# Softmax attention over 32 heads: four per-batch pipelines replaced by one pipeline of 32 slots, with all projections ahead of it

### What does this kernel compute?

```python
x = x + attn_b(_layernorm(x), Wq, bq, Wk, bk, Wv, bv, Wo, bo)

def attn_b(h, Wq, bq, Wk, bk, Wv, bv, Wo, bo):      # h: (4, 512, 256), 32 heads, dh = 8
    q, k, v = (split_heads(h @ W.T + b) for W, b in ((Wq, bq), (Wk, bk), (Wv, bv)))
    q, k = rope(q), rope(k)                          # two rotations, merged into one table in the kernel
    scores = einsum('bhqd,bhkd->bhqk', q, k) / sqrt(dh)
    weights = softmax(where(causal, scores, -inf))
    return merge_heads(einsum('bhqk,bhkd->bhqd', weights, v)) @ Wo.T + bo
```

### Which lines change?

All 16 token tiles (NT) are normalised, transposed, projected and rotated first; the results of all batches stay in SBUF (`qk_roped`, `v`). The bias of q, k and v is now added by a matmul with rows of ones, and ScalarE copies v out of PSUM, where VectorE added the bias before. Then 32 slots (NG) follow without a break, G running over batches and groups. The output projections of the first 12 tiles are in the last slot, those of the last 4 behind it, together with the normalised transposes of the first batch for the expert layer that follows. Within a slot the order of steps moves: the q stack from step 8 to 3, the k stack from 10 to 11, the output transposes from 5 to 7, the read of q from 9 to 4, the normalisation from 8 to 10, and the scores of a step all stand ahead of its keys. The loads of the next stage's weights are issued last instead of first.

```diff
-    STACK_AT, SCORE_STEPS, NEG_AT, OUT_AT, LAST_AT = [8, 10], 12, 14, 5, 1
+    NT = NB * BT
+    NG = NB * NHG
+    STACK_AT, READ_Q_AT, READ_K_AT = [3, 11], 4, 14
+    LAST_AT, OUT_AT, NORMALISE_AT = 1, 7, 10
+    SCORE_STEPS, NEG_AT = 12, 14
     STACK_FIRST = [4, 11]
...
+        def slots(engine, slot):
+            for G in range(3):
+                slot(G, G % 2)
+            with engine.Fori(0, (NG - 6) // 2) as t:
                 for p in range(2):
-                    slot(b, 2 * t + p + 1, 1 - p)
-            for g in range(NHG - 3, NHG - 1):
-                slot(b, g, g % 2)
-            slot(b, NHG - 1, (NHG - 1) % 2, norm=True)
...
+            def qkv(b, i):
+                n = b * BT + i
+                if i == 0:
+                    pe.wait_ge(xT_done, b + 1)
+                if n == 0:
+                    pe.wait_ge(w_loaded, 16)
+                    pe.wait_ge(bias_set, 1)
+                if n >= NPB:
+                    pe.wait_ge(rope_a, n - NPB + 1)
+                x = xT[b % 2]
+                for k in range(KD):
+                    nc.tensor.matmul(p_ps[n % NPB][:, :], x[:, k, i * P:(i + 1) * P], w[:, k, 0:2 * D],
+                                     start=(k == 0), stop=False)
+                nc.tensor.matmul(p_ps[n % NPB][:, :], ones[:, :], bias_rows[:, 0:2 * D], start=False, stop=True)\
+                    .then_inc(qk_ps, 1)
+                if n >= 2 * NSB and n % 2 == 0:
+                    pe.wait_ge(v_read, n // 2 - NSB + 1)
+                bank = s_ps[n // 2 % NSB][:, (n % 2) * D:(n % 2 + 1) * D]
+                for k in range(KD):
+                    nc.tensor.matmul(bank, x[:, k, i * P:(i + 1) * P], w[:, k, 2 * D:3 * D],
+                                     start=(k == 0), stop=False)
+                nc.tensor.matmul(bank, ones[:, :], bias_rows[:, 2 * D:3 * D], start=False, stop=True).then_inc(v_ps, 1)
...
-                first, last = at(g, 0), at(g, NHG - 1)
-                for u in range(NU):
-                    ahead = range(-(-NU * u // SCORE_STEPS), min(NU, -(-NU * (u + 1) // SCORE_STEPS)))
-                    if last or not ahead:
-                        keys(b, g, par, u)
-                        mask_keys(u)
-                    for n, a in enumerate([] if last else ahead):
-                        score(b, g + 1, 1 - par, a)
-                        if n == 0:
-                            keys(b, g, par, u)
-                            mask_keys(u)
-                    if u == LAST_AT and not first:
-                        weigh(b, g - 1, 1 - par, BT - 1)
-                    if u == OUT_AT and not first:
-                        out_tokens(b, g - 1)
-                    if not last and not at(g, NHG - 2) and u in STACK_AT:
-                        stack(b, g + 2, par, STACK_AT.index(u))
-                    if u % HG == HG - 1 and u > HG:
-                        weigh(b, g, par, u // HG - 1)
...
+            def slot(G, par):
+                first, last = at(G, 0), at(G, NG - 1)
+                stacking = not last and not at(G, NG - 2)
...
+                    if not last:
+                        for a in range(-(-NU * u // SCORE_STEPS), min(NU, -(-NU * (u + 1) // SCORE_STEPS))):
+                            score(G + 1, 1 - par, a)
+                    keys(G, par, u)
+                    if u == LAST_AT and not first:
+                        weigh(G - 1, 1 - par, BT - 1)
+                    if u == OUT_AT and not first:
+                        out_tokens(G - 1)
+                    if stacking and u in STACK_AT:
+                        stack(G + 2, par, STACK_AT.index(u))
+                    if u % HG == HG - 1 and u > HG:
+                        weigh(G, par, u // HG - 1)
+                    if u == NEG_AT and not last:
+                        neg(G + 1, 1 - par)
+                    if last and 2 <= u < NT - BT + 3:
+                        if u < NT - BT + 2:
+                            features(u - 2)
+                        if u > 2:
+                            project_out(u - 3)
+            transpose_x(0)
+            for n in range(NT):
+                qkv(n // BT, n % BT)
+                if n % BT == 1 and n // BT + 1 < NB:
+                    transpose_x(n // BT + 1)
+            pe.wait_ge(xT_done, NB)
+            pe.wait_ge(rope_a, NT)
+            pe.wait_ge(v_read, NT // 2)
+            pe.wait_ge(consts, 4)
+            stack(0, 0, 0)
+            stack(0, 0, 1)
+            for u in range(NU):
+                score(0, 0, u)
+                if u in STACK_FIRST:
+                    stack(1, 1, STACK_FIRST.index(u))
+            neg(0, 0)
+            pe.wait_ge(k_stacked, 2)
+            slots(pe, slot)
+            weigh(NG - 1, (NG - 1) % 2, BT - 1)
+            out_tokens(NG - 1)
+            features(NT - BT)
+            for n in range(NT - BT, NT):
+                if n + 1 < NT:
+                    features(n + 1)
+                project_out(n)
+                if n == NT - BT:
+                    transpose_x(NB)
...
+            def rope(n):
+                i, r = n % BT, n % 2
+                if n >= 2:
+                    dve.wait_ge(rope_done, n - 1)
+                dve.wait_ge(qk_ps, n + 1)
+                for s in range(2):
+                    q4 = p_ps[n % NPB][:, s * D:(s + 1) * D].rearrange("p (h d) -> p h d", d=BD)
+                    a4, b4 = (t[:, r, s, :].rearrange("p (h d) -> p h d", d=BD) for t in (t1, t2))
+                    nc.vector.tensor_tensor(a4, q4, cos[:, i, s, :].unsqueeze(1).to_broadcast([P, BH, BD]), ALU.mult)
+                    nc.vector.tensor_tensor(b4[:, :, 0:H2], q4[:, :, H2:BD],
+                                            sin[:, i, s, 0:H2].unsqueeze(1).to_broadcast([P, BH, H2]), ALU.mult)
+                    last = nc.vector.tensor_tensor(b4[:, :, H2:BD], q4[:, :, 0:H2],
+                                                   sin[:, i, s, H2:BD].unsqueeze(1).to_broadcast([P, BH, H2]), ALU.mult)
+                last.then_inc(rope_a, 1)
+            def read_k(G, par):
...
-                    if u == NORMALISE_AT and not at(g, 0) and not at(g, 1):
-                        normalise(b, g - 2)
+                    if at(G, 0) and u == STACK_FIRST[1]:
+                        read_k(1, 1)
+                    if u == NORMALISE_AT and not at(G, 0) and not at(G, 1):
+                        normalise(G - 2)
+                    if u == READ_K_AT and not at(G, 0) and not at(G, NG - 1):
+                        read_k(G + 1, 1 - par)
...
+            def slot(G, par):
+                if not at(G, NG - 1):
+                    maxima(G + 1, 1 - par)
+                    return
+                for n in range(NT - BT):
+                    if n == OUT_AT - 3:
+                        normalise(G - 1)
+                    residual(n)
+                dve.wait_ge(added, BT)
+                ln_stats(0)
+                ln_variance(0, 1, NB)
...
+                rope(n)
+                if n % BT == BT - 1 and n // BT + 2 < NB:
+                    ln_normalise(n // BT + 2)
+            nc.vector.tensor_copy(maskb[:, :], maskf[:, 1, :]).then_inc(consts, 1)
+            nc.vector.tensor_copy(identb[:, :], c.ident[:, :]).then_inc(consts, 1)
+            nc.vector.tensor_copy(identr[:, :], c.ident[:, :]).then_inc(consts, 1)
...
+            def read_x(b):
+                act.wait_ge(xT_ps, b + 1)
+                if 2 <= b < NB:
+                    act.wait_ge(v_ps, (b - 1) * BT)
+                for k in range(KD):
+                    last = nc.scalar.activation(xT[b % 2][:, k, :], x_banks(b)[k][:, :], ACT.Copy)
+                last.then_inc(xT_done, 1)
+            def read_v(j):
+                b, i = j // 2, j % 2 * 2
+                act.wait_ge(v_ps, 2 * j + 2)
+                for half in range(2):
+                    last = nc.scalar.activation(
+                        v[:, b * NHG:(b + 1) * NHG, i + half, :],
+                        s_ps[j % NSB][:, half * D:(half + 1) * D].rearrange("p (g d) -> p g d", g=NHG), ACT.Copy)
```

More of the change, by code:

```diff
@@ L1648, in _, with softmax_attention @@
                 place_soft(q)
[L1653 removed]
+def softmax_attention(nc, c):
     VC = 32
@@ L1730, in softmax_attention, with at, k_bank, x_banks @@
         block = ctx.enter_context(nc.Block())
-        def groups(engine, slot, b):
-            slot(b, 0, 0)
-            with engine.Fori(0, NHG // 2 - 2) as t:
+        def slots(engine, slot):
+            for G in range(3):
+                slot(G, G % 2)
+            with engine.Fori(0, (NG - 6) // 2) as t:
                 for p in range(2):
-                    slot(b, 2 * t + p + 1, 1 - p)
-            for g in range(NHG - 3, NHG - 1):
-                slot(b, g, g % 2)
-            slot(b, NHG - 1, (NHG - 1) % 2, norm=True)
[L1743 to L1763, removed]
+                    slot(2 * t + p + 3, 1 - p)
+            for G in range(NG - 3, NG):
+                slot(G, G % 2)
+        def at(G, n):
```

(289 more changed lines are left out.)

284 lines of the change are left out of this document (91 added, 193 removed).

### Where does the old version spend its time?

The page is one execution under the profiler, slowest core; times in us unless marked ns, Lnnn a source line. Parts: engine busy times, 40 slices in busy tenths (PEclk is TensorE's granted clock), DMA queues, the critical chain, the costliest instruction groups (busy, mean ns, idle before and its releaser), DMA issues. The chain is left out here.

```text
span 2166.6 us, 32189 instructions
## 1 busy us (share of the span) xinstructions
PE 1956.8 (90%) x10832; PEld 1443.4 (67%) x10832; DVE 1314.2 (61%) x3112; ACT 870.7 (40%) x1517; POOL 301.8 (14%) x394
## 2 busy tenths in 40 slices
PE   6999999999799999999779979789798899999998
PEld 3666666666477888888545545455455777888887
DVE  4666666666485555555556566566565666555554
ACT  2333333333264443343225435345256554343332
POOL 1222212222000000100211111110210000100100
PEclk9999999999999999999869889989799899999999
DMA  9300000000216331311111011011010144223111
GB/s 342 105 1 1 1 0 0 0 1 1 67 50 151 84 94 46 99 41 48 63 26 33 11 34 31 14 34 26 18 33 20 52 88 135 76 66 94 46 51 53
DMA packets 66232, 115.68 MB, mean 53 GB/s; under 512 B 14264, under 2 KB 30776, under 8 KB 65720
## 3 DMA queue, kind: packets, MB, share of 16 engines
q1 hardware_dynamic: 66104, 114.05, 19.0%
HBM read 83.15 MB, written 24.04 MB: 49 GB/s over the span
## 5 line engine op out<-in xcount | busy, mean ns | idle before, releaser
L2099 DVE CUSTOM_DVE_ANT_0 b_ps_scores<-b_ps_scores,b_mask_wide 128x384 f32<-128x384 f32 (+3 forms) x512 | 245.7, 510 | 141.6 <-PE b_ps_scores L1854 138.4
L2244 ACT ACTIVATE b_exp<-b_ps_by_keys 128x256 f32<-128x256 f32 (+3 forms) x512 | 209.7, 441 | 166.0 <-PE b_ps_by_keys L1892 162.9
L1854 PE MATMUL b_ps_scores<-b_k_stack,b_q_stack_one 128*128 128x384 f32 (+3 forms) x512 | 190.5, 422 | 34.4 <-DMA b_q_stack_one<-b_q_stack 31.5
L1888 PE MATMUL b_ps_by_keys<-b_q_stack_neg,b_k_stack_one 128*128 128x256 f32 (+3 forms) x512 | 182.8, 376 | 14.4 <-ACT b_exp L2244 11.5
L1634 POOL CAST f_low_rank_stack<-f_soft_stack 64x1024 fp32r<-64x1024 f32 x64 | 71.2, 1112 | 804.7 <-PE f_ps_up L1116 666.7
L536 POOL TENSOR_TENSOR a_roped<-a_roped,a_rope_sin 128x512 f32<-128x512 f32 x80 | 123.8, 1547 | 414.2 <-DVE a_rope_sin L435 414.2
L1503 ACT ACTIVATE f_hidden_high<-f_gated 128x512 fp32r<-128x512 f32 (+1 forms) x120 | 75.8, 632 | 245.8 <-PE f_ps_down_low L1141 123.2
L1854 PEld LDWEIGHTS b_ps_scores<-b_k_stack,b_q_stack_one 128*128 128x128 f32 x512 | 103.1, 222 | 85.9 <-issue 42.5
L307 PE MATMUL a_ps_proj<-xT,a_w_qkv 128*128 128x512 f32 x320 | 154.2, 605 | 4.9 <-DVE a_rope_sin L435 4.7
L1503 ACT ACTIVATE f_low_rank_stack<-xT 64x1024 fp32r<-64x1024 f32 x128 | 135.0, 1055 | 54.6 <-DVE xT L1331 53.0
L1297 DVE TENSOR_TENSOR f_hidden_low<-f_gated,f_hidden_high 128x512 fp32r<-128x512 f32 (+1 forms) x120 | 82.7, 689 | 109.4 <-ACT f_hidden_high L1503 108.8
(11 more groups left out here) (252 smaller groups left out, 4702.6 us busy)
## 6 DMA issues: line engine op xcount, KB each, us to landing
f_scalar_rows<-scalars SPq DMA_DIRECT2D x64, 256.0 KB
soft_rows<-f_softT SPq DMA_DIRECT2D x8, 1024.0 KB, 7.1
f_soft_rows<-soft_rows SPq DMA_DIRECT2D x32, 256.0 KB, 3.2
b_k_stack_one<-b_k_stack SPq DMA_DIRECT2D x128, 64.0 KB, 2.0
f_scalar_rows<-scalars SPq DMA_DIRECT2D x64, 96.0 KB, 2.5
b_q_stack_one<-b_q_stack SPq DMA_DIRECT2D x128, 48.0 KB
w_copy<-in_w1p SPq DMA_DIRECT2D x1, 4800.0 KB, 27.0
e_first_layer<-in_w SPq DMA_DIRECT2D x1, 3840.0 KB, 38.8
```

The lines of the kernel that those rows point to most:

```text
L1854: nc.tensor.matmul(s_ps[u % NSB][:, 0:N], qz[:, par, h, qi * P:(qi + 1) * P], ks[:, par, 0:N], start=True, stop=True).then_inc(scored, 1)
L1888: nc.tensor.matmul(bank[:, 0:N], kz[:, par, h, kj * P:(kj + 1) * P], qn[:, par, kj * P:S], start=True, stop=False, skip_group_check=True)
L2099: nc.vector.tensor_tensor_reduce(bank, bank, mask_s[:, S - (qi + 1) * P:S], -1.0, 3e38, ALU.add, ALU.min, nmax[:, qi, h:h + 1]).then_inc(m ...
L2244: nc.scalar.activation(ex[:, kj % 2, h, 0:S - kj * P], p_ps[u % NPB][:, 0:S - kj * P], ACT.Exp)\
```

### How fast was the old version?

| what | value |
| --- | --- |
| median of the runs | 2160.41 us |
| profiled execution: its own time, its span | 2168.39 us, 2166.6 us |
| TensorE busy, whole span | 1956.8 us (90%) |
| VectorE, ScalarE, GpSimd busy | 1314.2 us (61%), 870.7 us (40%), 301.8 us (14%) |
| scores (L1854), TensorE idle before them | 34.4 us, of which 31.5 us ended by the DMA of `q_stack_one` |
| keys (L1888), TensorE idle before them | 14.4 us, of which 11.5 us ended by the exponentials |
| exponentials (L2244), ScalarE idle before them | 166.0 us, of which 162.9 us ended by the keys' mask matmul |

### Faster or slower?

The edit saved 1.1% of the run time.

| | before | after |
| --- | --- | --- |
| median of the runs | 2162.15 us (4 runs, 2160.15 to 2172.83) | 2140.03 us (4 runs, 2133.62 to 2145.19) |
| span of the profiled execution | 2166.6 us | 2139.1 us |
| TensorE busy | 1956.8 us | 1947.9 us |
| mean granted clock | 0.951 | 0.966 |

The ratio is 0.9886 with a 95% interval of 0.9843 to 0.9929: faster by about 1.1%, 22 us in the medians and 27.5 us between the two profiled spans. The forecast was 2087 us, 75 us less than before, with a range of 2066 to 2112 us; the measured time lies 53 us above the forecast, outside the range.

A forecast was written before the change was run, and what follows sets the result against it. TensorE was taken to set the pace in the slots, with the pipeline draining between batches. 124 - 38 - 15 - 2 + 8 = 77 us gained, less 3 us for the stall, gave 2087 us, range 2066 to 2112.

The forecast's parts named there:

- a new stall of about 1.4 us a slot: Before the q transposes, moved to step 3: TensorE waits about 1.4 us a slot for GpSimd's split, behind the v copy.
- the earlier read gives back most of that: Within a slot: scores no longer wait for the q DMA and VectorE catches up, leaving 0.1 us lost over 30 slots.
- The three borders: Between batches of the softmax attention: the pipeline drains and fills once in place of four times, gaining 3 x 41.5 = 124 us.
- the longer first slots: At the start of a batch: the two longer first slots occur once in place of four times, 8 us gained.
- the 12 projections ahead: Ahead of the first slot: twelve more token tiles are projected, about 3.1 us of TensorE each, adding 38 us.
- the last slot: Twelve output projections, about 1.4 us each, move into this slot, which has no scores of a next group: 15 us added.
- the tail: Behind the last slot, up to the expert layer: said to gain 2 us, entered in the sum as minus 2.
- The strongest way to slower: In the slots: nothing absorbs the stall, later steps wait 3 us more each, 93 us lost, about 2176 us; slower: chance 0.03.

### Why the forecast of 2087 us was wrong

**The main cause.** The change moved the transposes of the stacked q from step 8 of a slot to step 3. GpSimd's split of q and k into high and low halves, which they read, was not done by then, because it stood behind a copy of v that waits for the slot's step 1. TensorE stood idle for 1.4 us or 1.7 us in turn, and in every second slot its granted clock then fell to 0.50 for about 3.4 us. The slots became 15.37 us long in the mean where 13.3 had been forecast (13.2 and 0.1 for the stall). With the split put ahead of the copy of v, and TensorE's order untouched, they were 12.85 us and the kernel took 2070.36 us: the late split took back some 70 us of what the pipeline gains (2068.1 against 2139.1 us in the spans).

**The step that failed.** The forecast saw this stall and sized its idle time nearly right ("a new stall of about 1.4 us a slot", measured 1.57 in the mean), but held that "the earlier read gives back most of that", and took 0.1 us a slot, 3 us in all, from no row. What the slots measured, in four kernels:

| kernel | mean of 29 slots |
| --- | --- |
| old order of steps in the new pipeline | 13.48 us |
| new order, split put ahead of the copy of v | 12.85 us |
| new order, late split, stall filled with unused matmuls | 14.61 us |
| the change as it is, stall idle | 15.37 us |

So the new order gives back 0.63 us, half of the 1.3 assumed. The stall costs 1.76 us (14.61 - 12.85), a little more than its idle time; its slots at full clock are 14.4 us with and without the filler. The clock costs 0.76 us more (15.37 - 14.61), a term that the sum did not have at all, though before the change the stretch between two batches, in which TensorE waited, had shown a granted clock of 0.70. The cost over the old order is 1.9 us a slot in place of 0.1.

The Trainium skill, in TensorE: Matmul & The Clock Gate, section "HAM oscillation — how this bites in real kernels", describes a loop in which the wait for data in each turn brings the clock down again, so that the cost is paid in every turn and not once. This trace agrees in kind, with a granted clock of 0.94 over each 60 us of the slots after the change (0.92 in the first), and 1.00 once the idle time was gone or filled. It differs in that the clock fell in every second turn and not in each.

**The pipeline's own terms.** They were the three borders (124 us gained), the longer first slots (8 gained), the 12 projections ahead (38 lost), the last slot (15 lost) and the tail (2): 77 us gained in sum. The sum held: with the old order of steps kept in the new pipeline the kernel took 2088.22 us, 79 us less than the kernel before beside it (2167.46). That it came so close is in part luck, since the single terms fit less well and their errors offset one another. From the first to the last output copy, where borders, first slots and last slot come to 117 us, it gained 114.8 (425.8 against 540.6). Up to the first output copy the kernels of the new pipeline came 31.3 to 35.5 us later than before, where 38 had been put down; that a tile took 2.9 us and not 3.1 explains 2.4 us of it. The last two slots took 10 us more (35.5 against 25.4), not 15. The tail to the expert layer was said to gain 2 us but was subtracted in the sum; it did gain, 9.3 us against 11.2, so this sign was an error of some 4 us in the sum.

The difference of 27.5 us between the two spans, before and after the change, is made up so: 31.3 us later at the first output copy, 59.3 us less from the first to the last (481.3 against 540.6), 1.9 us less in the tail, and 2.4 us more in the expert layer behind it, which was not looked into.

**The strongest way to slower** was that nothing absorbs the stall and later steps wait in turn, for 3 us more a slot. Its first half came true, and its size was nearer than that of the forecast: 1.9 us a slot, 55 us in 29 slots. The rest of it was the clock, and not later steps that wait in turn. The direction, faster, was right for its reason: the pipeline without borders gains more than the stall costs, since with the old order of steps kept it alone is worth 3.8% (ratio 0.9622).

### What carries over to other kernels?

When a consumer moves to an earlier step, look at where its producer stands in the order of the producer's own engine, and what stands ahead of it: here GpSimd's order held a split that could have started behind a copy whose result was not due until the next slot. Swapping the two is worth 70 us (2070.36 against 2140.03 us). On the engine that sets the pace count a new wait in full, and set a gain against it only where the trace shows a wait that goes away (here 0.5 us for the DMA of q). A wait of TensorE that comes back in every turn of a loop can need a second term for the clock; filling it with unused matmuls tells that term from the wait itself.

### What did the runs show of the hardware that was not expected?

Short idle times were followed by a drop of the clock. After the change TensorE idled 1.41 to 1.43 us in one slot and 1.70 to 1.76 us in the next, in turn, and 1.3 to 1.4 us behind the end of the longer one the granted clock fell from 1.00 to 0.50 (2.4 to 1.2 GHz) for about 3.4 us. It did so in every second slot up to the last stalls (16.3 and 14.4 us in turn over 28 intervals). Behind the shorter idle time it fell once, at 1170.7 us, in the first slot of the series. With the idle time gone, or filled with unused matmuls, it stayed at 1.00 through all these slots. Before the change it had fallen only now and then within a batch (slots of 14.6 to 15.1 us beside those of 13.2).

The sum of the busy time does not tell these cases apart. TensorE was busy in some 52 of 60 us after the change and in 57 or 58 without the idle time, but with the old order of steps in the new pipeline it was busy in 54.93 to 55.49 of each 60 us, and only one of six such stretches, with 55.12, was at a clock of 0.94 and the others at 1.00. The fall in that one came at 1305.6 us, where the longest idle time just before was 0.57 us, for the DMA of q. Why it came there and not in the other slots, no run shows.
